# Cross-attention heads in pairs, attend and output projection lagging by one and two slots

## The chip, the core and the metric

One core of a Trainium2 chip runs the whole kernel. The metric is the device time of one execution in microseconds; the profile is of one execution, and its times count from that execution's start. TensorE is PE, its weight load PEld, VectorE DVE, ScalarE ACT, GpSimd POOL, and SyncE, which issues the loads, SP.

## The reference, cut to what matters

Two layers on x of shape (4, 256, 256). The change lies in the second layer's attention over a context and the input together:

```python
q = rms_norm((x @ wq) per head) ; k = rms_norm((x @ wk) per kv head) ; v = x @ wv
q, k = rope(q), rope(k)                      # 16 heads of 128, 4 kv heads
k_full = concat([k_ctx, k]) ; v_full = concat([v_ctx, v])   # 64 + 256 keys
scores = q @ k_full.T / sqrt(128) + mask     # own keys causal, context keys open
out = softmax(scores) @ v_full ; x = x + out @ wo
```

ahead of it stand the first layer's attention and quantized feed-forward, behind it a second attention of 16 heads and a mixture of four experts.

## The kernel before, in words

Five functions run one after the other, with all semaphores cleared and a barrier of all engines between them. `layer1_ctx_attention` is the third. Its work is 16 groups n, one for each batch and kv head, of G = 4 query heads j. Each engine has its own program, written by hand, in order, and each step waits on counting semaphores; n = 0 and n = 15 are written out, the 14 between run in a hardware loop (`Fori`). Numbers are kept in pairs of 16-bit parts, high and low: ScalarE makes the high part of a PSUM tile (`..._hi`), VectorE the rest (`..._lo`), and a product is three matmul passes.

A head goes through: `q_project` (TensorE), `q_squares` with an accumulated sum (ScalarE), `q_inv`, the inverse root (GpSimd), `q_rope` (VectorE), `rope_sum` (GpSimd), `q_turn`, four-byte transposes (TensorE), `q_hi`, `q_lo`, `score`, `row_max` and a bias for the exponential (VectorE), `exponent` and the row sums (ScalarE), `row_inv`, the normalization (192 columns by ScalarE in `prob_norm`, 320 by VectorE in `row_inv`), `prob_turn`, `prob_hi`, `prob_lo`, `attend`, `out_hi`, `out_lo`, `out_project`; after four heads `group_out` and `residual`. A slot j of group n does the turn of head j, the score of head j + 1, the projections of the next group and, in the same slot, attend of head j; the output projection is that of head j - 1. The causal mask is put into the scores by TensorE: a matmul of two 16-bit tiles, `ident_bf` and `causal_bf`, opens each accumulation. A score bank is free for the next head when the exponential has read it. Once a group, `kv_project`, `k_squares`, `k_inv`, `k_rows`, `k_sum`, `k_turn`, `k_hi`, `k_lo`, `v_hi` and `v_lo` make the next group's keys and values.

Beside this, the stage prepares the next stage's weights: SP loads four pieces of 128 KB a group into `piece`, on one semaphore, and only after the last piece of the group before has been split; `piece_hi` (ScalarE) and `split_piece` (GpSimd) scale a piece and split it in high and low.

## Time and profile before

| | us |
|---|---|
| runs, median (lowest to highest) | 835.5 (835.15 to 835.92) |
| the profiled execution | 833.94 |
| its span | 832.2 |
| context stage, layer norm to last group's copy | 68.8 to 428.6 |
| busy over the span: PE, DVE, ACT, POOL | 709.9, 668.9, 571.8, 526.3 |

The profiled execution is 1.7 us longer than its span and 1.6 us under the median. Matmuls overlap in the records, so the busy time of PE is no measure of its fullness; the chain through the engines is read from starts. In a timeline row the number in brackets is the idle time ahead of the instruction, with what ended it.

### The profile page before, as it was taken

The numbers are of one execution on the slowest core, as the hardware profiler recorded it, in microseconds if no ns is written. First come the engines' busy times: TensorE is split into PE (matmuls) and PEld (weight loads), VectorE is DVE, ScalarE is ACT, GpSimd is POOL, SyncE is SP. The second block draws the span as 40 slices with busy tenths as digits, with TensorE's granted clock in tenths as the row PEclk, the third lists the DMA queues.
The fourth block names the chain that finished last, engine by engine and source line by source line (L and its number), as shares of the span: only waits on it lengthen the run. The fifth ranks groups of instructions, "written<-read, shape, count | busy, mean of one in ns | idle before, by whom it ended". The sixth has DMA issues, their size and how long they took to land. (4 is left out here: it accounts for less than half of the span.)

```text
span 832.2 us, 25048 instructions
## 1 busy us (share of the span) xinstructions
PE 709.9 (85%) x6965; PEld 579.9 (70%) x6965; DVE 668.9 (80%) x1893; ACT 571.8 (69%) x1717; POOL 526.3 (63%) x662
## 2 busy tenths in 40 slices
PE   3424799999999999999845999999999999984787
PEld 2423677777777777777734788888888888872455
DVE  5987788888888888888867788888888888876687
ACT  6912677877788877777733677777777777773623
POOL 2711566777666766666664877777777777763223
PEclk9656999999999999999987999999999999996889
DMA  8301010000000000000013000000000000000000
GB/s 306 102 13 33 2 28 26 25 25 25 25 25 25 25 25 25 25 25 25 20 13 107 9 8 6 6 6 8 11 6 6 6 6 6 6 8 25 1 26 26
DMA packets 32429, 23.53 MB, mean 28 GB/s; under 512 B 6800, under 2 KB 30480, under 8 KB 31888
## 3 DMA queue, kind: packets, MB, share of 16 engines
q1 hardware_dynamic: 32400, 23.17, 9.5%
q8 instruction: 15, 0.25, 0.1%
q14 instruction: 14, 0.11, 0.1%
HBM read 22.11 MB, written 1.05 MB: 28 GB/s over the span
## 5 line engine op out<-in xcount | busy, mean ns | idle before, releaser
L1754 POOL TENSOR_TENSOR rope_a<-rope_a,rope_b 128x512 f32<-128x512 f32 x64 | 81.5, 1273 | 45.0 <-DVE rope_b L1632 44.8
L1408 PE MATMUL ps<-w_fqkv,hT 128*128 (+1 forms) x768 | 97.9, 278 | 1.5 <-DVE hT L247 1.5
L1747 POOL TENSOR_TENSOR rope_a<-qk_raw,tab_cos 128x512 f32<-128x512 f32 x64 | 82.3, 1285 | 22.9 <-DVE qk_raw L1616 20.8
L1022 ACT ACTIVATE prob<-ps,exp_bias,small 128x192 f32<-128x192 f32 (+1 forms) x128 | 71.2, 560 | 19.7 <-DVE exp_bias L1163 17.9
L1408 PEld LDWEIGHTS ps<-w_fqkv,hT 128*128 (+1 forms) x768 | 72.9, 99 | 12.3 <-DVE hT L247 1.9
L1272 POOL TENSOR_TENSOR rope_b<-rope_b 128x256 f32<-128x256 f32 x64 | 46.7, 729 | 50.6 <-DVE rope_b L1147 50.6
L1544 ACT ACTIVATE prob<-prob,neg_max 128x128 f32<-128x128 f32 (+1 forms) x128 | 57.2, 448 | 25.1 <-DVE neg_max L1649 23.0
L913 PE MATMUL ps<-probT,vpair 128*128 128x128 f16 (+1 forms) x768 | 64.1, 233 | 11.8 <-DVE probT L1180 10.4
L913 PEld LDWEIGHTS ps<-probT,vpair 128*128 (+1 forms) x768 | 52.8, 98 | 20.3 <-DVE probT L1180 18.0
L886 PE MATMUL ps<-kT,qkT 128*128 (+2 forms) x576 | 63.2, 238 | 0.0
L1537 ACT ACTIVATE qkT<-ps 128x512 f16<-128x512 f32 x64 | 38.2, 598 | 31.7 <-PE ps L1435 31.7
L926 PE MATMUL ps<-w_xo,oT 128*128 (+1 forms) x384 | 53.4, 274 | 1.9 <-DVE oT L1186 0.9
L1483 PE MATMUL ps<-w_fo,oT 128*128 (+1 forms) x384 | 54.1, 279 | 1.1 <-DVE oT L1669 1.1
L855 PE MATMUL ps<-w_xq_moe,hT 128*128 (+1 forms) x768 | 54.8, 221 | 0.0
L1663 DVE TENSOR_TENSOR probT<-ps,probT 128x384 f16<-128x384 f32 x64 | 35.4, 553 | 23.3 <-ACT probT L1560 23.3
L1421 PE MATMUL ps<-w_fqkv,hT 128*128 (+1 forms) x384 | 53.2, 275 | 0.0
L1553 ACT ACTIVATE prob<-prob,inv_sum 128x128 f32<-128x128 f32 (+1 forms) x128 | 51.2, 448 | 0.8 <-DVE inv_sum L1658 0.8
L1616 DVE SCALAR_TENSOR_TENSOR qk_raw<-w_xkv,ps 128x512 f32<-128x512 f32 x64 | 43.7, 682 | 7.7 <-issue 5.1
L855 PEld LDWEIGHTS ps<-w_xq_moe,hT 128*128 (+1 forms) x768 | 48.3, 99 | 1.6
L1159 DVE TENSOR_REDUCE neg_max<-ps 128x1 f32<-128x192 f32 (+1 forms) x128 | 47.9, 416 | 1.8 <-PE ps L886 0.4
L1260 POOL TENSOR_TENSOR small<-small,neg_half 128x2 f32<-128x2 f32 x64 | 45.3, 708 | 5.0
L1030 ACT ACTIVATE prob<-prob,inv_sum 128x192 f32<-128x192 f32 x64 | 29.0, 453 | 26.5 <-DVE inv_sum L1170 26.4
(230 smaller groups left out, 2180.5 us busy)
## 6 DMA issues: line engine op xcount, KB each, us to landing
w_fo<-in_L_xattn_wq SPq DMA_DIRECT2D x2, 1024.0 KB, 9.9
w_fo<-in_L_xattn_wo SPq DMA_DIRECT2D x2, 1024.0 KB, 5.6
piece<-in_L_ffn_wq SPq DMA_DIRECT2D x16, 128.0 KB, 2.2
piece<-in_L_ffn_wk SPq DMA_DIRECT2D x16, 128.0 KB, 2.2
piece<-in_L_ffn_wv SPq DMA_DIRECT2D x16, 128.0 KB, 2.3
piece<-in_L_ffn_wo SPq DMA_DIRECT2D x16, 128.0 KB, 2.2
piece<-in_L_ffn_we SPq DMA_DIRECT2D x32, 64.0 KB, 1.8
x<-in_x SPq DMA_DIRECT2D x2, 512.0 KB, 6.4
```

Of the source, the lines that this page charges most:

```text
L855: last = nc.tensor.matmul(q_rows[j % 2][:, P * t:P * t + P], hT[:, a, c, bass.ds(b * S + t * P, P)], m.w_xq[:, w, c, bass.ds(h * HD, HD)], ...
L886: last = nc.tensor.matmul(bank(2, at, at + width), m.qkT[:, j % 2, a, P * t:P * t + P], m.kT[:, n % 2, w, k0:k0 + width], start=False, sto ...
L913: last = nc.tensor.matmul(ps_o[:, o0:o0 + w_], m.vpair[:, n % 2, a, t], m.probT[:, j % 2, w, p0:p0 + w_], start=(t == 2 and i == 0), stop= ...
L926: last = nc.tensor.matmul(bank(5, 256 * t, 256 * t + 256), m.oT[:, j % 2, a, P * t:P * t + P], m.w_xo[:, w, h], start=(j == 0 and i == 0 a ...
L1022: nc.scalar.activation(m.prob[:, j % 2, a0:a1], bank(2, a0, a1), ACT.Exp, bias=m.exp_bias[:, j % 2, t:t + 1], scale=rq[:, j, t:t + 1], acc ...
L1408: last = nc.tensor.matmul(bank(j % 2, 256 * t, 256 * t + 256), hT[:, a, c, bass.ds(b * S + t * P, P)], m.w_fqkv[:, w, c, 0:2, bass.ds(h * ...
L1421: last = nc.tensor.matmul(bank(2, 256 * t, 256 * t + 256), hT[:, a, c, bass.ds(b * S + t * P, P)], m.w_fqkv[:, w, c, 2, bass.ds(h * HD, 2 ...
L1483: last = nc.tensor.matmul(bank(6, 256 * t, 256 * t + 256), m.oT[:, j % 2, a, P * t:P * t + P], m.w_fo[:, w, h], start=(j == 0 and i == 0 a ...
L1544: nc.scalar.activation(m.prob[:, j % 2, a0:a1], m.prob[:, j % 2, a0:a1], ACT.Exp, scale=-1.0, bias=m.neg_max[:, j % 2, t:t + 1], accum_out ...
L1553: nc.scalar.activation(m.prob[:, j % 2, a0:a1], m.prob[:, j % 2, a0:a1], ACT.Copy, scale=m.inv_sum[:, j % 2, t:t + 1]).then_inc(s["norm"], 1)
L1747: nc.gpsimd.tensor_tensor(m.rope_a[:, j % 2], qk_raw[j % 2], m.tab_cos[:].rearrange("p t k d -> p t (k d)"), ALU.mult).then_inc(s["ra"], 1)
L1754: nc.gpsimd.tensor_tensor(m.rope_a[:, j % 2], m.rope_a[:, j % 2], m.rope_b[:, j % 2], ALU.add).then_inc(s["rope"], 1)
```

## The change

- Heads go in pairs (jp) through q's projection, squares, rope, turn, high and low part: tiles are 512 columns instead of 256. Squares are written out by ScalarE and summed by VectorE (`q_sum`).
- In the score, the matmuls with the mask are gone; keys are laid out in 448 columns so that each half of the rows takes one run of matmuls. VectorE's `row_max` adds a mask tile as it copies the scores to `prob`, and takes the maximum in the same instruction. The exponential reads `prob` in SBUF, and the next score waits for the maximum alone.
- ScalarE normalizes both halves; VectorE's part of it is gone.
- In a slot TensorE attends the head before and projects the output of the head before that; `out_hi` and `out_lo` follow.
- Each of the four pieces has its own semaphore and is loaded as soon as the same piece of the group before is split.
- The tables of the rope are filled for both heads of a pair; the mask is built in this stage by GpSimd and kept for the next. TensorE's program has one more group (n = 14) written out. The two casts for the mask in the first function go.

```diff
-            nc.vector.tensor_copy(m.ident_bf[:], m.ident)
-            nc.vector.tensor_copy(m.causal_bf[:], m.cst("causal"))
...
-    q_rows = [bank(0, 0, 256), bank(4, 0, 256)]
+    q_rows = [bank(0), bank(4)]
...
+    halves_of_scores = ((0, 192), (192, 512))
...
-                sp.dma_start(m.piece[:, 3], wf_o[:, n]).then_inc(s["load"], 16)
+                for i, k in enumerate(("wq", "wk", "wv", "wo")):
+                    done(sp, s["wlo"], 4 * n + i - 3)
+                    if i < 3:
+                        sp.dma_start(m.piece[:, i].rearrange("p (c d) -> p c d", c=C),
+                                     wf[k][:, :, bass.ds(n * HD, HD)]).then_inc(s[f"load{i}"], 16)
+                    else:
+                        sp.dma_start(m.piece[:, 3], wf_o[:, n]).then_inc(s[f"load{i}"], 16)
...
-                sp.wait_ge(s["wlo"], 4 * n)
...
+                for t, at in ((0, 128), (1, 64), (1, 256), (2, 384)):
+                    last = nc.tensor.transpose(bank(6, at, at + P), k_a[:, t], m.ident)
...
+            def q_project(n, jp, t):
...
+                kp = 2 * n + jp
+                if t == 0:
+                    done(pe, s["ra"], kp - 1)
+                    done(pe, s["rb"], kp - 1)
+                for c in range(C):
+                    for i, (a, w) in enumerate(PASSES):
+                        last = nc.tensor.matmul(q_rows[jp][:, 256 * t:256 * t + 256],
+                                                hT[:, a, c, bass.ds(b * S + t * P, P)],
+                                                m.w_xq[:, w, c, bass.ds(h * HD, 2 * HD)],
+                                                start=(c == 0 and i == 0), stop=(c == C - 1 and i == 2))
...
+            def q_turn(n, jp):
+                kp = 2 * n + jp
+                pe.wait_ge(s["rope"], kp + 1)
+                done(pe, s["qhi"], kp)
+                done(pe, s["qlo"], kp)
+                for hp in range(2):
+                    for t in range(2):
+                        at = 256 * hp + P * t
+                        last = nc.tensor.transpose(bank(1, at, at + P), qa[jp][:, 2 * t + hp], m.ident)
                 last.then_inc(s["qT"], 1)
...
+                if j % 2 == 0:
+                    pe.wait_ge(s["qlo"], 2 * n + j // 2 + 1)
+                    pe.wait_ge(s["qhi"], 2 * n + j // 2 + 1)
...
-                done(pe, s["exp"], 2 * k)
                 done(pe, s["max"], 2 * k)
...
+                for t, (a0, a1) in enumerate(halves_of_scores):
+                    q0 = 256 * (j % 2) + P * t
                     for i, (a, w) in enumerate(PASSES):
-                        for at, k0, width in spans:
-                            last = nc.tensor.matmul(bank(2, at, at + width), m.qkT[:, j % 2, a, P * t:P * t + P],
-                                                    m.kT[:, n % 2, w, k0:k0 + width], start=False, stop=(i == 2),
-                                                    skip_group_check=True)
+                        last = nc.tensor.matmul(bank(2, a0, a1), m.qkT[:, j // 2, a, q0:q0 + P],
+                                                m.kT[:, n % 2, w, P * t:P * t + a1 - a0], start=(i == 0), stop=(i == 2),
+                                                skip_group_check=True)
...
-            def slots(n, first, last):
+            def slots(n, first, left):
                 for j in range(4):
-                    if not (last and j == 3):
+                    if j < 3 or left >= 1:
                         score(n + (j + 1) // 4, (j + 1) % 4)
                     prob_turn(n, j)
-                    if j == 0 and not last:
+                    if j == 0 and left >= 1:
                         kv_project(n + 1, 0)
-                    if not (last and j >= 2):
-                        q_turn(n + (j + 2) // 4, (j + 2) % 4)
+                    if j == 0:
+                        q_turn(n, 1)
+                    if j == 2 and left >= 1:
+                        q_turn(n + 1, 0)
+                    if j == 1 and left >= 1:
+                        kv_project(n + 1, 1)
+                    if j == 2 and left >= 1:
+                        k_turn(n + 1)
+                    if j < 3 and left >= 1:
+                        q_project(n + 1, int(j > 0), int(j != 1))
+                    if j == 3 and left >= 2:
+                        q_project(n + 2, 0, 0)
                     if not (first and j == 0):
-                        out_project(n - (j == 0), (j - 1) % 4)
-                    if j == 1 and not last:
-                        kv_project(n + 1, 1)
-                    if j == 2 and not last:
-                        k_turn(n + 1)
-                    if not last:
-                        q_project(n + 1, j)
-                    attend(n, j)
+                        attend(n - (j == 0), (j - 1) % 4)
+                    if not (first and j < 2):
+                        out_project(n - (j < 2), (j - 2) % 4)
...
+                nc.scalar.activation(m.kT[:, n % 2, 0], bank(6, 64, 512), ACT.Copy).then_inc(s["khi"], 1)
...
+            def q_squares(n, jp):
...
+                kp = 2 * n + jp
+                act.wait_ge(s["q"], kp + 1)
+                done(act, s["sqs"], kp)
+                nc.scalar.activation(squares, q_rows[jp], ACT.Square, scale=MEAN_SQ).then_inc(s["sq"], 1)
...
+            def q_hi(n, jp):
+                kp = 2 * n + jp
+                act.wait_ge(s["qT"], kp + 1)
+                done(act, s["score"], 2 * kp - 2)
+                nc.scalar.activation(m.qkT[:, jp, 0], bank(1), ACT.Copy).then_inc(s["qhi"], 1)
...
-                done(act, s["pT"], k - 1)
                 done(act, s["inv"], k - 1)
-                for t, (a0, a1) in enumerate(((0, 192), (192, 512))):
-                    nc.scalar.activation(m.prob[:, j % 2, a0:a1], bank(2, a0, a1), ACT.Exp,
+                for t, (a0, a1) in enumerate(halves_of_scores):
+                    nc.scalar.activation(m.prob[:, j % 2, a0:a1], m.prob[:, j % 2, a0:a1], ACT.Exp,
                                          bias=m.exp_bias[:, j % 2, t:t + 1], scale=rq[:, j, t:t + 1],
                                          accum_out=m.row_sum[:, j % 2, t:t + 1]).then_inc(s["exp"], 1)
...
+                for t, (a0, a1) in enumerate(halves_of_scores):
+                    nc.scalar.activation(m.prob[:, j % 2, a0:a1], m.prob[:, j % 2, a0:a1], ACT.Copy,
+                                         scale=m.inv_sum[:, j % 2, t:t + 1]).then_inc(s["norm"], 1)
...
+                act.wait_ge(s[f"load{j}"], 16 * (n + 1))
...
             def slots(n, first, last):
                 for j in range(4):
+                    if not (first and j < 2):
+                        out_hi(n - (j < 2), (j - 2) % 4)
+                    if j == 2 and not first:
+                        group_out(n - 1)
+                    piece_hi(n, j)
                     prob_hi(n, j)
-                    if j != 0 and not (last and j >= 2):
-                        q_hi(n + (j + 2) // 4, (j + 2) % 4)
-                    if j == 2 and not last:
-                        k_hi(n + 1)
                     if not (last and j == 3):
                         exponent(n + (j + 1) // 4, (j + 1) % 4)
                     if j == 0:
-                        q_hi(n, 2)
+                        q_hi(n, 1)
                     if j == 0 and not last:
                         k_squares(n + 1)
                     if j == 1 and not last:
                         v_hi(n + 1)
+                    if j == 2 and not last:
+                        q_hi(n + 1, 0)
+                        k_hi(n + 1)
                     if not (last and j == 3):
                         prob_norm(n + (j + 1) // 4, (j + 1) % 4)
-                    out_hi(n, j)
-                    if not last:
-                        q_squares(n + 1, j)
-                    if j == 0 and not first:
-                        group_out(n - 1)
-                    piece_hi(n, j)
+                    if j % 2 == 0 and not last:
+                        q_squares(n + 1, j // 2)
...
+                nc.vector.tensor_tensor(m.kT[:, n % 2, 1], bank(6, 64, 512), m.kT[:, n % 2, 0],
...
+            def q_rope(n, jp):
...
+                kp = 2 * n + jp
+                rows = q_rows[jp].rearrange("p (t d) -> p t d", t=4)
+                dve.wait_ge(s["sq"], kp + 1)
+                done(dve, s["qT"], kp - 1)
+                done(dve, s["rope"], kp)
+                nc.vector.tensor_tensor(qa[jp], rows, tabq_cos, ALU.mult).then_inc(s["ra"], 1)
+                nc.vector.tensor_tensor(halves(qb), swap_halves(rows), halves(tabq_sin), ALU.mult).then_inc(s["rb"], 1)
...
+            def q_sum(n, jp):
+                kp = 2 * n + jp
+                dve.wait_ge(s["sq"], kp + 1)
+                done(dve, s["exp"], 4 * kp - 4)
+                sums = rq[:, 2 * jp:2 * jp + 2].rearrange("p h t -> p t h")
+                nc.vector.tensor_reduce(sums, squares.rearrange("p (t h d) -> p t h d", t=2, h=2), AX.X,
+                                        ALU.add).then_inc(s["sqs"], 1)
...
                 k = 4 * n + j
                 dve.wait_ge(s["score"], k + 1)
-                for t, (a0, a1) in enumerate(((0, 192), (192, 512))):
-                    nc.vector.tensor_reduce(m.neg_max[:, j % 2, t:t + 1], bank(2, a0, a1), AX.X, ALU.max,
-                                            negate=True).then_inc(s["max"], 1)
+                done(dve, s["pT"], k - 1)
+                nc.vector.memset(m.max_gate[:], 0.0)
+                for t, (a0, a1) in enumerate(halves_of_scores):
+                    nc.vector.tensor_tensor_reduce(m.prob[:, j % 2, a0:a1], bank(2, a0, a1), m.mask[:, a0:a1], 1.0, -3e38,
+                                                   ALU.add, ALU.max,
+                                                   m.neg_max[:, j % 2, t:t + 1]).then_inc(s["max"], 1)
...
+                nc.vector.scalar_tensor_tensor(out=m.exp_bias[:, j % 2], in0=m.neg_max[:, j % 2], scalar=-1.0,
+                                               in1=rq[:, j], op0=ALU.mult, op1=ALU.mult).then_inc(s["bias"], 1)
...
-                dve.wait_ge(s["inv"], k + 1)
-                nc.vector.tensor_scalar(m.prob[:, j % 2, 192:512], m.prob[:, j % 2, 192:512],
-                                        m.inv_sum[:, j % 2, 1:2], None, ALU.mult, ALU.add,
-                                        accum_out=m.norm_sum[:, j % 2, 0:1]).then_inc(s["norm1"], 1)
...
                 for j in range(4):
                     if not (last and j == 3):
                         row_max(n + (j + 1) // 4, (j + 1) % 4)
+                    if not (first and j < 2):
+                        out_lo(n - (j < 2), (j - 2) % 4)
                     prob_lo(n, j)
-                    if not (last and j >= 2):
-                        q_lo(n + (j + 2) // 4, (j + 2) % 4)
+                    if j % 2 and not last:
+                        q_rope(n + 1, j // 2)
                     if j == 2 and not last:
-                        k_lo(n + 1)
-                    if not (last and j >= 1):
-                        q_rope(n + (j + 3) // 4, (j + 3) % 4)
+                        q_sum(n + 1, 0)
                     if not (last and j == 3):
                         row_inv(n + (j + 1) // 4, (j + 1) % 4)
-                    out_lo(n, j)
+                    if j == 0:
+                        q_lo(n, 1)
                     if j == 0 and not last:
                         k_rows(n + 1)
                     if j == 1 and not last:
                         v_lo(n + 1)
+                    if j == 2 and not last:
+                        q_lo(n + 1, 0)
+                        k_lo(n + 1)
+                    if j == 3 and not last:
+                        q_sum(n + 1, 1)
...
+            for dst, w, tab, f in ((m.tab_cos[:, :, 0], 0, cos, HD ** -0.5), (m.tab_cos[:, :, 1], 0, cos, HD ** -0.5),
...
+            def q_inv(n, jp):
...
+                sums = rq[:, 2 * jp:2 * jp + 2].rearrange("p h t -> p (h t)")
+                pool.wait_ge(s["sqs"], kp + 1)
+                nc.gpsimd.tensor_tensor(sums, sums, eps, ALU.add).then_inc(s["rq0"], 1)
+                pool.wait_ge(s["rq0"], kp + 1)
+                nc.gpsimd.tensor_tensor(sums, sums, m.neg_half[:, 0:4], ALU.pow).then_inc(s["rq"], 1)
...
+                nc.gpsimd.tensor_tensor(qa[jp], qa[jp], qb, ALU.add).then_inc(s["rope"], 1)
...
+                pool.wait_ge(s[f"load{j}"], 16 * (n + 1))
...
-                    if not (last and j >= 1):
-                        rope_sum(n + (j + 3) // 4, (j + 3) % 4)
-                    if not (last and j >= 1):
-                        q_inv(n + (j + 3) // 4, (j + 3) % 4)
-                    if j == 1 and not first:
+                    if j % 2 and not last:
+                        rope_sum(n + 1, j // 2)
+                    if j >= 2 and not last:
+                        q_inv(n + 1, j - 2)
+                    if j == 3 and not first:
                         residual(n - 1)
                     split_piece(n, j)
...
+            nc.gpsimd.memset(m.mask[:], 0.0).then_inc(s_mask, 1)
+            pool.wait_ge(s_mask, 1)
+            nc.gpsimd.tensor_copy(m.mask[:, 0:128], m.cst("causal")).then_inc(s_mask, 1)
+            nc.gpsimd.tensor_copy(m.mask[:, 384:512], m.cst("causal")).then_inc(s_mask, 1)
...
-            nc.gpsimd.memset(m.mask[:], 0.0).then_inc(s_mask, 1)
```

## Rows read from the trace of the kernel before

**Rows 1.** Windows: stretch, length, busy (x) of PE, PEld, DVE, ACT, POOL, clock, DMA

```profile
118.00:400.00 282.00, 268.71 (x3036) 222.00 (x3033) 239.01 (x708) 225.18 (x838) 196.82 (x321) 1.00 0.09 26
```

**Rows 2.** Timeline of ScalarE: start, duration, instruction, idle before it

```profile
221.54 0.51 ACT L1022 ACTIVATE prob<-ps,exp_bias,small 128x192 f32<-128x192 f32 x1 [0.19 <-DVE exp_bias L1163]
...
228.71 0.51 ACT L1022 ACTIVATE prob<-ps,exp_bias,small 128x192 f32<-128x192 f32 x1 [0.91 <-DVE exp_bias L1163]
...
234.07 0.51 ACT L1022 ACTIVATE prob<-ps,exp_bias,small 128x192 f32<-128x192 f32 x1
...
238.58 0.51 ACT L1022 ACTIVATE prob<-ps,exp_bias,small 128x192 f32<-128x192 f32 x1
...
412.23 0.51 ACT L1022 ACTIVATE prob<-ps,exp_bias,small 128x192 f32<-128x192 f32 x1 [0.42 <-DVE exp_bias L1163]
...
417.10 0.42 ACT L1047 ACTIVATE w_fqkv<-piece 128x256 f16<-128x256 f32 x1 [0.95 <-DMA piece<-in_L_ffn_wo]
...
428.62 0.60 ACT L1059 ACTIVATE qk_raw<-ps 128x512 f32<-128x512 f32 x1 [1.07 <-PE ps L926]
```

**Rows 3.** Timeline of TensorE, one trip of the loop

```profile
220.03 0.60 PE L901 MATMUL ps<-const,prob 128*128 128x128 f32 x4
...
220.47 0.72 PE L836 MATMUL ps<-w_xkv,ctxT 128*128 x6
...
222.52 0.41 PE L867 MATMUL ps<-const,rope_b 128*128 128x128 f32 x2
...
225.41 0.22 PE L882 MATMUL ps<-causal_bf,ident_bf 128*128 128x128 bf16 x1
...
225.77 0.57 PE L886 MATMUL ps<-kT,qkT 128*128 x3
```

**Rows 4.** Timeline of GpSimd, the same trip

```profile
224.32 0.20 POOL L1251 TENSOR_TENSOR small<-small 128x3 f32<-128x3 f32 x1 [1.95 <-ACT xn L980]
...
224.59 0.85 POOL L1253 TENSOR_TENSOR small<-small,neg_half 128x3 f32<-128x3 f32 x1
...
227.99 0.67 POOL L1298 TENSOR_TENSOR w_fqkv<-xn,w_fqkv 128x256 f32 x1 [0.21 <-POOL xn L1295]
```

**Rows 5.** Timeline of VectorE, the same trip

```profile
226.08 0.86 DVE L1125 SCALAR_TENSOR_TENSOR xn<-ps,small,rope_a 128x128 f32<-128x128 f32 x3
...
227.37 0.74 DVE L1159 TENSOR_REDUCE neg_max<-ps 128x1 f32<-128x192 f32 x2
...
228.15 0.53 DVE L1163 TENSOR_TENSOR exp_bias<-neg_max,small 128x2 f32<-128x2 f32 x1
...
228.60 0.68 DVE L1180 TENSOR_TENSOR probT<-ps,probT 128x512 f16<-128x512 f32 x1
...
229.20 0.41 DVE L1152 TENSOR_TENSOR qkT<-ps,qkT 128x256 f16<-128x256 f32 x1
```

**Rows 6.** Groups by form, whole span; the first is one line's min/median/max in ns

```profile
L1163 DVE TENSOR_TENSOR exp_bias<-neg_max,small x64: 160/464/615, 92.0 to 421.5; 128x2 f32<-128x2 f32 x64
...
L1173 DVE TENSOR_SCALAR_CACHE_REDUCE prob<-prob,inv_sum 128x320 f32<-128x320 f32 x64 | 35.0, 546 | 2.3
...
L1649 DVE CUSTOM_DVE_ANT_0 prob<-ps,mask 128x256 f32<-128x256 f32 x64 | 26.9, 420 | 0.0
...
L1037 ACT ACTIVATE probT<-ps 128x512 f16<-128x512 f32 x64 | 38.5, 602 | 2.8 <-PE ps L901 1.5
...
L1553 ACT ACTIVATE prob<-prob,inv_sum 128x256 f32<-128x256 f32 x64 | 31.6, 493 | 0.0
...
L1022 ACT ACTIVATE prob<-ps,exp_bias,small 128x320 f32<-128x320 f32 x64 | 38.9, 609 | 0.0
...
L1754 POOL TENSOR_TENSOR rope_a<-rope_a,rope_b 128x512 f32<-128x512 f32 x64 | 81.5, 1273 | 45.0 <-DVE rope_b L1632 44.8
...
L1796 POOL TENSOR_TENSOR small<-small,neg_half 128x4 f32<-128x4 f32 x2 | 2.2, 1108 | 0.8 <-DVE small L1700 0.8
```

**Rows 7.** Timeline of VectorE, tables ahead of the layer norm

```profile
73.07 0.48 DVE L1220 SCALAR_TENSOR_TENSOR tab_sin<-rope_a,const 128x128 f32<-128x128 f32 x2
```

177 lines of the change are left out of this document (52 added, 125 removed).

## The prediction

> **What bounds the kernel now.** I read the windows first [rows 1]: in the context stage's loop, from 118 to 400 us, TensorE is busy 268.7 of 282 us, VectorE 239.0, ScalarE 225.2, GpSimd 196.8, at a granted clock of 1.00. The matmul figure counts overlapping records, so I don't take it as a bound. By the spacing of starts in one trip of the loop I estimate the work per group of four heads at TensorE some 18.0 us, VectorE 17.6, ScalarE 15.7, GpSimd 14.7 to 15.9, and a group takes 21.19 us: the second exponential of a group starts at 221.54 and, nine groups on, at 412.23 [rows 2]. So no engine is full; a chain through all of them sets the pace. It is read off the starts of the exponentials: 7.17 us from head 1 to head 2, 5.36 to head 3, 4.51 to the next group's head 0, and the remaining 4.15 to its head 1 [rows 2]. I call these A, B, C and D.
>
> A is long because the next group's keys are made in it. TensorE turns the probabilities at 220.03, projects k from 220.47 to 222.52, and only then turns q [rows 3]; the squares of k lead to GpSimd's inverse roots, 224.32 to 225.44 [rows 4]; VectorE starts k's rope at 226.08, the row maximum at 227.37, the bias at 228.15, and that bias takes 0.53 us for two numbers a partition [rows 5]. In B and D VectorE does a bias, a low half of the probabilities, q's low half and its rope before the reciprocal that ScalarE wants.
>
> **Work removed and added.** Per group I price in start-to-start times. A 128x512 operation on VectorE holds it 0.60 us (228.60 to 229.20) and is finished after 0.68; a 128x256 one is about 0.33 [rows 5]. Rope in pairs: two 512-wide for four 256-wide, 1.20 for 1.32. Low half of q: 0.60 for 0.66. New is the sum of squares over 512 columns, put at 0.60 (bounds: 0.55, a 320-wide form [rows 6], and 0.79, the 512 columns of the row maximum between the starts at 227.37 and 228.15). The normalization of 320 columns, 0.546 us with an accumulator read, leaves VectorE [rows 6]. The masked maximum is of the form of L1649, 0.420 us for 256 columns [rows 6]; at about 1.04 ns a column the 192 and 320 come to 0.35 and 0.49, as the two reductions of now, which take 0.78 to the bias. VectorE ends at some 16.5 with the holds of the bias, from 17.6. ScalarE gains four 320-wide normalizations, and loses eight squares with accumulator reads per pair of pairs: 15.7 to about 16.4. TensorE drops two mask matmuls and three narrow ones per head, and halves the number of the projections' matmuls at twice the width: 18.0 to 17.6. GpSimd: 512-wide sums at 1.273 for two of 0.73, and the inverse roots four wide at 1.108 us [rows 6], half as often: about 14.5. These are savings in no engine that is full, so they count only where they lie on the chain.
>
> **The chain after the change**, from the order written in each engine's list. Semaphore hops are 0.03 to 0.05 us (bias ends 228.68, exponential starts 228.71).
>
> A. The turn of head 0 starts 1.12 us ahead of head 1's exponential (turn 0.60 for four transposes [rows 3], probT's copy 0.602 [rows 6] which lets the next start after 0.49, and hops). Turn 0.44, k projection 2.05, four transposes of q 0.60: 3.09. From there to GpSimd's start is 1.39 now (222.93 to 224.32), with a 256-wide copy; 512-wide it is 0.10 more: 1.49. Inverse roots 1.12 and a hop: 1.15. k rope 1.29 (226.08 to 227.37), maximum 0.78, bias 0.16 plus its hold 0.1 and a hop: 1.07. Sum 8.09, less 1.12: 6.97, now 7.17. The output's low half is no longer ahead of k's rope, since attend lags a slot; what gives the gain back in part is the wait for the inverse roots, which the old wait for the output had covered.
>
> B. VectorE is free 0.09 before the exponential starts. Output low 0.34, probability low 0.60, rope pair 1.20: 2.05. Reciprocal and hops 0.19. Then ScalarE, in order: two normalizations 0.80 (L1553 is 0.493 for 256 columns [rows 6], 0.11 less to the next start), output copy 0.27, group copy 0.48, piece 0.30, probT copy 0.49: 2.34. Sum 4.58, now 5.36. The next head's maximum and bias are ready at about 4.5 and just hidden: score no longer waits for the exponential, only for the masked copy of the scores.
>
> C. Exponential 1.10 (the PSUM form is 0.609 for 320 columns [rows 6]; reading SBUF I bound it by 0.99, a tenth less, as its 192- and 320-wide parts can hardly undercut the 0.493 for 256 columns of L1553, and by 1.20, and keep today's 1.10). Pair's q copy 0.60 and hop, q low 0.60, k low 0.61 (448 columns), hops 0.06: 3.00. Score: now 0.93 from 225.41 to the end of the last three [rows 3], with two mask matmuls and three narrow ones fewer 0.82. Maximum and hop 0.81, bias 0.16, hold 0.1, hop 0.03. Sum 4.89 with rounding, now 4.51. Here both pair-wide copies of q lie on the path, where a 256-wide one lay beside work.
>
> D. To the reciprocal as in B, 2.05 and 0.19; normalizations 0.90, turn 0.60, hops 0.06, probT copy 0.49. Sum 4.29, now 4.15.
>
> 6.97 + 4.58 + 4.89 + 4.29 = 20.73 us, against 21.19: 0.46 less a group, about 15 groups, 6.9 us.
>
> **The hold of the bias.** [Rows 6] has it between 0.160 and 0.615 us, median 0.464, over 64. The one of 228.15 ends at 228.68 [rows 5], just as a GpSimd difference of 0.67 us that began at 227.99 does [rows 4], so it is held up to the end of the GpSimd instruction beside it. The new bias also has two small SBUF inputs. By my schedule it meets GpSimd hardly in A (end of k's sum) and not in C; I take 0.1 in each, with ends 0 and 0.45 each. The Trainium skill, SBUF — State Buffer, section "SBUF: two separate sides", has VectorE and GpSimd contend for one exclusive pair of ports when VectorE reads two SBUF inputs, the later one waiting out the whole instruction of the other. By that rule, with which this row agrees, the hold could reach the whole of a pair-wide rope sum.
>
> **Outside the loop.** The tables of cosine and sine are now filled for both heads of a pair: one more 256-wide and one more two-part one, 0.34 and 0.40 [rows 7], ahead of the layer norm's application: +0.74. Before the first exponential VectorE has two ropes of 1.20 instead of three of 0.66, two sums 1.20, a 512-wide q low for two narrow, a wider k low, and the score of about 0.9, which now has nothing under it: 5.7 for 3.0, of which about 1.1 falls into VectorE's wait for v's high part: +1.6. First group and the group before the last: the unrolled one has the k projection without the slow issue of the loop (2.05 against about 1.0): −0.5, since GpSimd bounds it next. In the last group ScalarE waits 0.95 us for the piece at 417.10 [rows 2], because all four loads are let go by the last piece before; with a semaphore for each piece that wait goes. From 412.23 to the group's copy at 428.62 is 16.4; after: 4.1 + 3.6 + 7.1 for the last heads (exponential, norm, turn, copy, low, attend, copy, low, projection) and 0.3 in hand, 15.1: −1.3. In the loop the loads are waited for only now and then, so the semaphores are worth nothing there. They put four waits on SP's queue in place of one; nothing but those loads is behind them. The mask moves to this stage's GpSimd, which has nothing to do there until k's squares, and out of the next stage, where GpSimd waits for VectorE's row statistics right behind it: 0 (its three operations would be about a microsecond without that cover). The two casts in the first stage lie under VectorE's wait for TensorE's scores: 0, or a few tenths.
>
> **Sum.** −6.9 −0.5 +0.74 +1.6 −1.3 = −6.4 from the profiled execution's 833.94: 827.6. The runs' median is 1.56 above that execution: 829.
>
> **Rivals.**
> (1) GpSimd holds the bias as today, or longer. For it: the median hold of today is 0.30 us (0.464 less 0.160), and the sums are 1.27 long now [rows 6]. Against it: the split of the pieces, beside which it falls today, starts at another point. With 0.45 in A and C and one more hit of 0.45 in B the group is 21.9 us: +10 to +11, 846. It decides from 0.6 us a group. Chance 0.18, with 838 to 846.
> (2) GpSimd's own tail. In slot 3 it has rope sum 1.27, inverse roots 1.3, residual 1.27 and a split (two operations like the 0.67 at 227.99 [rows 4], and a hop) and then k's inverse roots. Counted from the exponential of head 0 it is done at 7.55, and k's squares at 7.7, so 0.2 of slack; if it is 0.5 late the 0.46 is gone and the time is 835. Chance 0.12.
> (3) The lag frees the chain altogether, and the fullest engine sets the pace, TensorE at 17.6 us: −54, about 782; halfway 808. For it, the engines' idle time; against it, ScalarE and VectorE alternate in every slot. Chance 0.07.
> (4) The forecast, 0.63; its own range is 820 (k projection issued at the pace of the v projection, no holds, the short exponential: 20.2 us) to 834.
>
> **Range and chances.** A measurement here can tell about 0.2%, 1.7 us. Rivals 2 and part of 1 above and half of 3 below: 815 to 840. Faster: 0.63 less 0.02, and 0.07: 0.68. Same 0.12. Slower 0.20.
>
> **What would show it.** Starts of exponentials by slot: 7.0, 4.6, 4.9, 4.3. In A: k's rope waiting on GpSimd's inverse roots. In C: the maximum waiting for the score, that for k low. L1163's successor near 0.26 us on average. The exponentials near 0.5 and 0.6 us. First exponential 2.3 us later than now. No DMA wait in the last group. Wrong would be: TensorE's turn of q waiting for the pair's sum on GpSimd; a hold of over 0.4; exponentials of over 0.7 us from SBUF; a k projection that is not 2 us.

## The result and the profile after

The changed kernel takes 857.14 us (median of 4 runs, 856.54 to 858.05); the kernel before, on the same chip, 835.33. The ratio is 1.029, with a 95% interval from 1.027 to 1.031. The forecast was 829, faster, with a range of 815 to 840; it is wrong in sign, and the time lies outside the range. The profiled execution has a span of 854.4 us, against 832.2.

The windows over the context loop (stretch, length, busy time of PE, PEld, DVE, ACT, POOL, granted clock) of the changed kernel:

```profile
118.00:400.00 282.00, 241.85 (x2283) 193.60 (x2281) 200.66 (x659) 218.71 (x635) 167.95 (x226) 1.00 0.08 23
```

Beside [rows 1] every engine is less busy, at the same granted clock of 1.00, VectorE by 38 us. The window holds fewer groups, 12.5 of 22.65 us instead of 13.3 of 21.19: per group ScalarE's busy time rises from 16.9 to 17.6 us, the others' falls. No engine is full: the waits grew. ScalarE's timeline (start, duration, instruction, idle time before it) shows where:

```profile
96.23 0.55 ACT L1020 ACTIVATE prob<-prob,exp_bias,small 128x192 f32<-128x192 f32 x1 [4.80 <-DVE exp_bias L1172]
...
241.16 0.55 ACT L1020 ACTIVATE prob<-prob,exp_bias,small 128x192 f32<-128x192 f32 x1 [0.95 <-DVE exp_bias L1172]
...
246.33 0.55 ACT L1020 ACTIVATE prob<-prob,exp_bias,small 128x192 f32<-128x192 f32 x1 [0.37 <-DVE exp_bias L1172]
...
252.00 0.55 ACT L1020 ACTIVATE prob<-prob,exp_bias,small 128x192 f32<-128x192 f32 x1 [0.21 <-DVE exp_bias L1172]
...
256.34 0.54 ACT L1020 ACTIVATE prob<-prob,exp_bias,small 128x192 f32<-128x192 f32 x1
...
263.81 0.55 ACT L1020 ACTIVATE prob<-prob,exp_bias,small 128x192 f32<-128x192 f32 x1 [0.95 <-DVE exp_bias L1172]
...
435.94 0.54 ACT L1020 ACTIVATE prob<-prob,exp_bias,small 128x192 f32<-128x192 f32 x1
...
452.77 0.60 ACT L1057 ACTIVATE qk_raw<-ps 128x512 f32<-128x512 f32 x1 [1.38 <-PE ps L921]
```

The exponentials at 241.16, 246.33, 252.00, 256.34 and 263.81 are those of heads 2, 3, 0, 1 and 2: B is 5.17, C 5.67, D 4.34 and A 7.47 us, a group 22.65 instead of 21.19 [rows 2] or of the forecast's 20.73. Over the whole stage: the first exponential is at 96.23 instead of 92.18 (+4.05), from there to head 1 of the last group 339.71 instead of 320.05 (+19.66), from that head to the copy of the last group 16.83 instead of 16.39 (+0.44), and everything behind takes 2.0 less. The sum is +22.2, the difference of the spans.

What A and C wait for is seen on TensorE. Its timeline in the same trip (score of head 0, turn of head 0's probabilities, k projection in two rows, turn of q):

```profile
249.84 0.87 PE L883 MATMUL ps<-kT,qkT 128*128 x6 [1.42 <-DVE kT L1133]
...
255.08 0.66 PE L896 MATMUL ps<-const,prob 128*128 128x128 f32 x4 [0.41 <-ACT prob L1029]
255.60 0.93 PE L832 MATMUL ps<-w_xkv,ctxT 128*128 x6
256.45 1.41 PE L832 MATMUL ps<-w_xkv,hT 128*128 x12
257.96 0.63 PE L867 MATMUL ps<-const,rope_b 128*128 128x128 f32 x4
```

and on VectorE, where the two low halves of C are followed by a wait for that score:

```profile
245.74 0.55 DVE L1172 SCALAR_TENSOR_TENSOR exp_bias<-neg_max,small 128x2 f32<-128x2 f32 x1
...
248.12 0.69 DVE L1157 TENSOR_TENSOR qkT<-ps,qkT 128x512 f16<-128x512 f32 x1 [0.23 <-ACT qkT L1013]
248.73 0.61 DVE L1133 TENSOR_TENSOR kT<-ps,kT 128x448 f32 x1
250.87 0.06 DVE L1165 MEMSET max_gate<- 128x1 f32 x1 [1.52 <-PE ps L883]
...
261.50 0.87 DVE L1122 SCALAR_TENSOR_TENSOR xn<-ps,small,rope_a 128x128 f32<-128x128 f32 x3 [1.46 <-POOL small L1268]
```

```profile
PEld ps L926 <- issue: 9.5, 40, 0.3
PEld ps L882 <- issue: 6.6, 27, 0.3
PEld ps L844 <- issue: 5.5, 13, 0.4
```

```profile
PEld ps L883 <- issue: 20.5, 12, 1.7
PEld ps L832 <- issue: 13.6, 14, 1.0
PEld ps L908 <- issue: 7.9, 18, 0.6
```

The three largest sum to 21.6 us before and to 42.0 after. Not all of that is on the path: the 1.7 us ahead of the score at 249.84 are mostly the wait for k's low half, which ends at 249.34, so no more than 0.50 of them can be issue. What is on the path, the experiments have to say.

### The profile page after: what moved, and what is told of

Same layout as the page of the kernel before. It is cut to its first block and busy times, and to the rows that moved or that the text cites. A ratio compares the mean times of both kernels' runs of the same rounds, so it can differ in the third digit from the quotient of the medians.

```text
span 854.4 us, 23194 instructions
## 1 busy us (share of the span) xinstructions
PE 695.8 (81%) x6277; PEld 561.7 (66%) x6277; DVE 643.1 (75%) x1894; ACT 582.3 (68%) x1525; POOL 504.2 (59%) x566
## 5 line engine op out<-in xcount | busy, mean ns | idle before, releaser
L1020 ACT ACTIVATE prob<-prob,exp_bias,small 128x192 f32<-128x192 f32 (+1 forms) x128 | 75.6, 592 | 28.7 <-DVE exp_bias L1172 28.7
L1288 POOL TENSOR_TENSOR rope_b<-rope_b,qk_raw 128x512 f32<-128x512 f32 x32 | 40.7, 1271 | 88.3 <-DVE qk_raw L1144 88.3
L883 PE MATMUL ps<-kT,qkT 128*128 (+2 forms) x384 | 54.0, 277 | 25.4 <-DVE kT L1133 23.5
L1560 ACT ACTIVATE prob<-prob,neg_max 128x128 f32<-128x128 f32 (+1 forms) x128 | 57.2, 447 | 24.8 <-DVE neg_max L1665 21.6
L1029 ACT ACTIVATE prob<-prob,inv_sum 128x192 f32<-128x192 f32 (+1 forms) x128 | 58.1, 505 | 14.6 <-DVE inv_sum L1179 13.4
L883 PEld LDWEIGHTS ps<-kT,qkT 128*128 128x128 f16 x384 | 33.8, 99 | 34.5 <-issue 25.2
L1167 DVE CUSTOM_DVE_ANT_0 prob<-ps,mask 128x192 f32<-128x192 f32 (+1 forms) x128 | 49.0, 420 | 7.7 <-issue 7.0
L1036 ACT ACTIVATE probT<-ps 128x512 f16<-128x512 f32 x64 | 38.2, 597 | 21.7 <-PE ps L896 21.4
L1184 DVE TENSOR_TENSOR probT<-ps,probT 128x512 f16<-128x512 f32 x64 | 43.7, 683 | 6.6 <-ACT probT L1036 6.6
```

The source lines that it names most:

```text
L883: last = nc.tensor.matmul(bank(2, a0, a1), m.qkT[:, j // 2, a, q0:q0 + P], m.kT[:, n % 2, w, P * t:P * t + a1 - a0], start=(i == 0), stop= ...
L1020: nc.scalar.activation(m.prob[:, j % 2, a0:a1], m.prob[:, j % 2, a0:a1], ACT.Exp, bias=m.exp_bias[:, j % 2, t:t + 1], scale=rq[:, j, t:t + 1],
L1029: nc.scalar.activation(m.prob[:, j % 2, a0:a1], m.prob[:, j % 2, a0:a1], ACT.Copy, scale=m.inv_sum[:, j % 2, t:t + 1]).then_inc(s["norm"], 1)
L1560: nc.scalar.activation(m.prob[:, j % 2, a0:a1], m.prob[:, j % 2, a0:a1], ACT.Exp, scale=-1.0, bias=m.neg_max[:, j % 2, t:t + 1], accum_out ...
```

## Experiments

Each experiment was timed in alternation with the kernel before, whose medians there were 833.1 to 834.1. Beside the changed kernel it took 835.33, so a difference from 857.14 can be off by 1 to 2 us; the ratios are free of that. Times are medians; the stretches A to D are read from the starts of the exponentials of one profiled execution, as above, and collected in the table behind the last experiment. Diffs are cut to the lines that show the idea.

**Without the pairs** (e_nopairs): the kernel before, with the lag, the masked maximum and the four semaphores; q's projection, rope, squares and copies stay one head at a time.

```diff
-            def q_project(n, jp, t):
+            def q_project(n, j):
-                nc.scalar.activation(m.qkT[:, jp, 0], bank(1), ACT.Copy)
+                nc.scalar.activation(m.qkT[:, j % 2, 0, 0:256], bank(1, 0, 256), ACT.Copy)
```

> The changed kernel with heads one by one as before the change: the lag of attend and output projection, the masked maximum on VectorE with exponential and both normalizations on ScalarE, and a semaphore for each piece stay; the pair-wide projection, squares, rope, turn and copies of q are undone. Theory P (the pair is the loss: its 512-wide q copies and the keys' copies come behind the exponential of slot 2, ahead of the next group's score): the stretch from head 3's exponential to the next group's head 0 goes from 5.67 back to some 4.5, a group to 21.0 to 21.4, the time to 830 to 838. Theory L (the lag or the masked maximum is the loss): it stays above 850.

830.71 us (827.40 to 831.27), ratio 0.995 (0.993 to 0.997). Putting the pairs on top of the rest costs 26 us (28 by the ratios); without them the change is a small gain.

**Without the lag** (e_nolag): the changed kernel with attend(n, j) in the turn's slot and the output projection one slot behind.

```diff
-                    if not (first and j == 0):
-                        attend(n - (j == 0), (j - 1) % 4)
-                    if not (first and j < 2):
-                        out_project(n - (j < 2), (j - 2) % 4)
+                    attend(n, j)
```

> The changed kernel with attend in the slot of its own head and the output projection one slot behind, as before the change; pairs, masked maximum and the pieces' semaphores stay. If the lag is what costs (two more small parts in front of each slot's maximum and probT copy), it falls below 850. If the lag helps, as the forecast had it, the wait for the output returns and it rises above 860, with a group at 23 us or more.

920.52 us, ratio 1.103 (1.099 to 1.107), 63 more than the changed kernel. VectorE waits for ScalarE's copy of the attended output, which stands behind what pairs and normalization added to ScalarE's list (total, times, longest):

```profile
DVE oT L1184 <- ACT oT L1048: 70.7, 42, 2.4
```

Not all of the 63 us is that wait. The granted clock over 118 to 400 us is 0.91 here and 1.00 in the changed kernel: some 50 of the 282 us ran at 0.50 (1.2 GHz). TensorE's work takes up to twice as long there, so by estimate up to 25 us of this window, and up to 33 of the whole loop, can be the clock's. At least some 30 us are the lag's.

**Copies ahead** (e_kfirst): the changed kernel, with q's and k's high halves ahead of head 3's exponential, and their low halves ahead of the sum of squares and the reciprocal.

```diff
                     prob_hi(n, j)
+                    if j == 2 and not last:
+                        q_hi(n + 1, 0)
+                        k_hi(n + 1)
                     if not (last and j == 3):
                         exponent(n + (j + 1) // 4, (j + 1) % 4)
```

> The changed kernel, in slot 2 alone with ScalarE's high parts of the next group's q pair and keys ahead of head 3's exponential, and VectorE's low parts of both ahead of its sum of squares and reciprocal. Order theory P: the score of the next group's head 0 starts some 1.3 us earlier after head 3's exponential, that exponential about 0.6 later: stretch C from 5.67 to 4.6 to 5.0 and a group 0.5 to 0.9 shorter, the time 844 to 850. Rival: the chain is bound elsewhere (VectorE's rope pair in slot 3), what C loses the others gain, 855 to 859.

848.30 us (847.04 to 848.82), ratio 1.017 (1.013 to 1.021): 8.8 less than the changed kernel. C falls from 5.67 to 4.59, and B grows by 0.47; the copies now stand at its end.

**TensorE's loop written out**, in the changed kernel (e_unroll_after) and in the one before (e_unroll_before). Every address is then a constant; order, waits and shapes stay.

```diff
-            with pe.Fori(1, N - 2) as n:
+            for n in range(1, N - 2):
                 slots(n, False, N - 1)
```

> The changed kernel with TensorE's loop of this stage written out with constants, the other engines' loops kept. Theory I (register arithmetic for addresses, issued behind a wait that ends late, is what the changed order has put on the chain: 0.50 us between the keys' low part and the score, 2.36 us for the k projection): both shrink, to about 0.1 and 1.1, a group by 1.0 to 1.6 us, the time to 834 to 843. Rival: the issue is no loss, or code loading takes its place: 853 to 860.

> The kernel before with TensorE's loop of this stage written out with constants. Writing it out took 22 us off the changed kernel. If the register arithmetic was as exposed before the change (k projection 2.05 us against about 1.0): a group 0.5 to 1.0 shorter, 818 to 828. If it lay beside other waits before, and the change exposed it: 832 to 836.

835.25 us (833.05 to 840.53), ratio 1.003 (1.001 to 1.005), and 826.14 us, ratio 0.990 (0.988 to 0.992). The same edit takes 21.9 us off the changed kernel and about 7 (8 by the ratio) off the one before, so some 15 of the 22 us between the two kernels go with TensorE's loop. The other 7 to 9 stay: with both loops written out the changed kernel is still the slower one. In the first of them the score of C starts at 259.86, 0.21 behind the end of k's low half (259.04 + 0.61) instead of 0.50 (only 0.29 of the 0.50 goes with the loop):

```profile
259.04 0.61 DVE L1133 TENSOR_TENSOR kT<-ps,kT 128x448 f32 x1
260.84 0.06 DVE L1165 MEMSET max_gate<- 128x1 f32 x1 [1.18 <-PE ps L883]
```

```profile
259.86 0.81 PE L883 MATMUL ps<-kT,qkT 128*128 128x192 f16 x6 [0.93 <-DVE kT L1133]
```

**Lag alone, masked maximum alone, semaphores alone** (e_lag, e_mask, e_sems), each on the kernel before.

```diff
-                    if not (first and j == 0):
-                        out_project(n - (j == 0), (j - 1) % 4)
...
-                    attend(n, j)
+                    if not (first and j == 0):
+                        attend(n - (j == 0), (j - 1) % 4)
+                    if not (first and j < 2):
+                        out_project(n - (j < 2), (j - 2) % 4)
```

```diff
-                    nc.vector.tensor_reduce(m.neg_max[:, j % 2, t:t + 1], bank(2, a0, a1), AX.X, ALU.max,
+                    nc.vector.tensor_tensor_reduce(m.prob[:, j % 2, a0:a1], bank(2, a0, a1), m.mask[:, a0:a1], 1.0, -3e38,
```

```diff
-                sp.wait_ge(s["wlo"], 4 * n)
+                    done(sp, s["wlo"], 4 * n + i - 3)
```

> The kernel before with the lag alone: attend of the head before and output projection of the one before that, output copies and the group's residual moved with them as in the change; heads one by one, mask by TensorE, one semaphore for the pieces. The kernel with everything but pairs took 830.7. If the lag is what gained there: 818 to 832. If the masked maximum gained and the lag is neutral: 833 to 837.

> The kernel before with the masked maximum alone: VectorE adds the mask as it copies the scores and takes the maximum, the exponential and both normalizations are ScalarE's, the keys lie in 448 columns, the score waits for the maximum alone; no lag, no pairs. Gain theory (score freed from the exponential, mask matmuls gone): 820 to 831. Loss theory (ScalarE has 0.44 us more of normalization on the chain of each head, 1.8 us a group, and no lag to hide it): 845 to 870.

> The kernel before with a semaphore and a load of its own for each piece. The forecast has it take the 0.95 us wait of the last group and nothing in the loop: 833 to 835, inside what can be told. Rival: waits on several semaphores cost ScalarE and GpSimd issue time in each slot, 0.05 to 0.1 us: 837 to 841.

840.25 us, ratio 1.008 (1.006 to 1.010); 850.19, ratio 1.020 (1.018 to 1.022); 833.15, ratio 1.000 (0.998 to 1.001). Lag and mask lose alone, 7 and 17 us; lag, mask and semaphores together gain 3 to 4 (e_nopairs). The waits of e_mask show the link: VectorE waits for ScalarE's copy of the attended output, which stands behind the second normalization,

```profile
DVE oT L1180 <- ACT oT L1049: 66.9, 50, 1.6
```

for 66.9 us in place of 20.2 before; in e_nopairs, with the lag, for 10.8. With the lag alone the last group's copy is at 434.72, 6.1 later than before: 1.5 are there at the first exponential, and 4.3 come between the last group's head 1 and the copy. The lag also needs the semaphores: with one semaphore for all pieces ScalarE now waits for the loads, 32.9 us in 15 waits over the stage (1.5 us in 3 before, none in e_nopairs), the longest in the last group:

```profile
420.47 0.42 ACT L1050 ACTIVATE w_fqkv<-piece 128x256 f16<-128x256 f32 x1 [3.31 <-DMA piece<-in_L_ffn_wo]
```

So a semaphore for each piece is worth nothing that can be measured on the kernel before, where it only makes the last group 0.8 us shorter up to its copy; what it is worth beside the lag was not run.

**Only the k projection's addresses constant** (e_static_k). The loop stays; the k projection reads batch 0 and group 0 in every group, so its data are other than the reference's. The expectation speaks of the v projection too; the edit covers k's alone.

```diff
+                            if part == 0:
+                                b, g = 0, 0
                             rows = m.ctxT[:, a, c, b, :] if t == 0 else hT[:, a, c, bass.ds(b * S + t * P - P, P)]
```

> The changed kernel, with the k and v projections of every group taking the rows and weights of batch 0 and group 0, so that their addresses are constants (only the data read is other: the outputs are not the reference's; the instructions, their shapes and waits are the same, and the loop stays). If addresses from registers are what makes the k projection 2.36 us, it becomes about 1.0, the stretch from head 1 to head 2 falls from 7.47 to some 6.6, and the time by 0.7 to 1.1 us for each of 15 groups: 841 to 847. If the loop itself costs (its branch, the fetching of its code), the projection stays over 2 us and the time at 857. If the projection shortens but GpSimd's inverse roots are not ready for it, the time stays within 3 us of 857.

868.58 us, ratio 1.041 (1.039 to 1.043): slower by 11, which none of the three cases had. TensorE's timeline (k projection and turn of q; then v projection, q projection, attend, score of head 3):

```profile
260.83 0.50 PE L834 MATMUL ps<-w_xkv,ctxT 128*128 128x128 f16 x6
261.16 0.83 PE L834 MATMUL ps<-w_xkv,hT 128*128 128x128 f16 x12
261.83 0.61 PE L869 MATMUL ps<-const,rope_b 128*128 128x128 f32 x4
...
267.74 0.89 PE L834 MATMUL ps<-w_xkv,ctxT 128*128 x6 [1.77 <-DVE xn L1128]
268.55 1.25 PE L834 MATMUL ps<-w_xkv,hT 128*128 x12
269.63 1.24 PE L854 MATMUL ps<-w_xq_moe,hT 128*128 x6
270.66 1.81 PE L910 MATMUL ps<-probT,vpair 128*128 128x256 f16 x12
...
273.43 0.82 PE L885 MATMUL ps<-kT,qkT 128*128 x6
```

The k projection takes 1.00 us (260.83 to 261.83) in place of 2.36, with the loop in place. So the addresses that come from the loop's counter cost it 1.36 us, not the loop, and A falls from 7.47 to 6.76, as if the loop were written out. But B grows, in most trips from 5.17 to 6.93: from the start of the v projection to head 3's score it is 5.69 us now (267.74 to 273.43), and 3.73 in the changed kernel (263.03 to 266.76). Most of that is TensorE's clock. Windows of this trip (columns as above; the granted clock is the number behind POOL's count), with the one of the whole loop first:

```profile
118.00:400.00 282.00, 237.36 (x2230) 197.10 (x2228) 192.11 (x641) 213.20 (x616) 159.55 (x216) 0.94 0.08 23
...
266.00:268.00 2.00, 0.26 (x3) 0.21 (x3) 1.95 (x9) 0.60 (x1) 1.70 (x3) 1.00 0.18 61
268.00:270.00 2.00, 2.00 (x20) 1.55 (x20) 1.97 (x7) 1.28 (x4) 0.24 (x1) 0.97 0.23 66
270.00:272.00 2.00, 2.00 (x15) 1.61 (x13) 1.15 (x5) 1.72 (x5) 1.38 (x2) 0.50 0.00 0
272.00:274.00 2.00, 2.00 (x17) 1.61 (x15) 0.40 (x1) 0.76 (x2) 1.24 (x2) 0.68 0.00 0
```

TensorE is idle for 1.77 us, starts the v projection at 267.74, and falls to 0.50 (1.2 GHz) shortly before 270; the attend of twelve matmuls takes 1.81 us. The same run has a trip, from 285.30 to 307.63, in which the clock stays at 1.00, and there attend takes 1.04:

```profile
291.41 0.92 PE L834 MATMUL ps<-w_xkv,ctxT 128*128 x6 [1.74 <-DVE xn L1128]
...
293.99 1.04 PE L910 MATMUL ps<-probT,vpair 128*128 128x256 f16 x12
...
295.75 0.82 PE L885 MATMUL ps<-kT,qkT 128*128 x6
```

From v projection to score this trip has 4.34 us, B is 5.56 and the group 22.33. So of the 1.96 us between 3.73 and 5.69 some 0.6 are there at full clock, and 1.35 are the clock's. The 0.6 are mostly the v projection itself, 1.92 us (291.41 to 293.33) in place of 1.37. The register operations that make addresses, 46 ns for most, are in the records of the sequencer (source line, window 255 to 258 of the changed kernel, its k projection; then 267.4 to 270 of this one, its v projection):

```profile
L832 PEldq FUSED_REGOPS  x17: 46/46/154, 255.3 to 257.5; - x17
L834 PEldq FUSED_REGOPS  x12: 46/46/88, 267.5 to 269.1; - x12
```

The k projection has none of them here, and the v projection had 8 in the changed kernel: a part of the work on addresses has moved from one to the other. B is 0.93 us longer than 5.56 on average over 14 groups, 13 us in all; by this estimate the kernel would take some 856 us at full clock, 1 or 2 under the changed one, and the loss of 11 us is the clock's. What brings the fall is not shown: with the loop written out TensorE is idle for 1.90 us at the same place, and the clock stays at 1.00.

**Both causes away** (e_kfirst_unroll), and **without pairs, written out** (e_nopairs_unroll): the edits of above, combined.

> Two causes are held to make up the loss of the pairs: the pair-wide copies of q and of k behind slot 2's exponential (moving them ahead took 8.9 us off), and instructions of TensorE whose addresses come from registers, issued only once a late wait has ended (writing its loop out took 21.9 us off). If they are separate, the two edits together give 857.1 - 8.9 - 21.9 = 826.3, within 2 us. If both shorten the same stretch (the copy of k's low half to the score of head 0), part of it is gained once only: 831 to 834. If with both gone another engine is next, the same 831 to 834, but then ScalarE or VectorE has no idle time left in the loop.

> The change without its pairs (lag, masked maximum, a semaphore for each piece), and TensorE's loop written out. Issue from registers costs before some 9 us; if it costs as much here, where the k projection stands in the same place behind a wait, the time is 830.7 - 9 = 822, and both kernels are beaten. If ScalarE, with 0.4 us of normalization more in each slot, sets the pace here, no more than 2 us are gained: 829 or more. If the pairs as such are worth something once issue is free, the kernel with pairs, copies ahead and loop written out is faster than this one.

831.71 us (829.54 to 833.67), ratio 0.998 (0.997 to 0.999): they don't add up, the copies are worth 3.5 once the loop is written out. And 821.75 us (819.61 to 822.41), ratio 0.985 (0.983 to 0.987), the fastest of all. In the first, A is still 6.77. GpSimd shows what is late there: the squares of k are read out by 268.47, and the inverse roots start at 269.06, without a gap behind a piece's split:

```profile
268.25 0.22 ACT L983 ACTIVATION_READ_ACCUMULATOR xn<-ps 128x1 f32 x1
```

```profile
268.43 0.67 POOL L1312 TENSOR_TENSOR w_fo<-xn,w_fo 128x256 f32 x1 [0.21 <-POOL xn L1309]
269.06 0.20 POOL L1265 TENSOR_TENSOR small<-small 128x3 f32<-128x3 f32 x1
```

**GpSimd's tail** (e_tail): e_kfirst_unroll, with a group's sum into x moved behind k's inverse roots. `early` marks groups 0 and 1, in whose list it doesn't stand.

```diff
+                    if j == 0 and not early:
+                        residual(n - 2)
-                    if j == 3 and not first:
+                    if j == 3 and last:
                         residual(n - 1)
```

> The kernel with pairs, copies ahead and TensorE's loop written out (831.7), and GpSimd's addition of a group's output to x moved from slot 3 to slot 0 of the group after, behind the inverse roots of k. In that kernel the squares of k are done at 268.34 and the inverse roots start at 269.06, right behind a split of GpSimd, in the stretch from head 1 to head 2 of 6.77 us. If GpSimd's own tail is what is left of the loss of the pairs (it was rival 2 of the prediction, given 0.12), the roots start at 268.4, the stretch falls by 0.6 to 0.7, and the time by 9 or 10 us: 822, as without pairs. If the tail is only put off (the sum of k comes later and the v projection and the next score with it), half of it: 827. If something else is late beside the roots, 831.

828.57 us (824.84 to 833.23), ratio 0.992 (0.990 to 0.995): 3 less, not 9 (the profiled execution is the slowest of the six, 833.23, but its loop is regular). Counted from head 1's exponential the roots start 0.52 earlier, at 2.60 us instead of 3.12 (268.42), but A falls only from 6.77 to 6.58. The next split has moved with them, and the bias meets it:

```profile
271.68 0.67 POOL L1312 TENSOR_TENSOR w_fqkv<-xn,w_fqkv 128x256 f32 x1 [0.21 <-POOL xn L1309]
```

```profile
271.87 0.50 DVE L1172 SCALAR_TENSOR_TENSOR exp_bias<-neg_max,small 128x2 f32<-128x2 f32 x1
```

The bias takes 0.50 us instead of 0.16, and ends at 272.37 as the split does, at 272.35. The Trainium skill, SBUF — State Buffer, section "SBUF: two separate sides", has the later of a VectorE operation with two SBUF inputs and a GpSimd one that reads SBUF wait out the other; the trace agrees, 0.34 us here, 14 times in A. A trip of the same run shows A without both: in the first one after group 0 GpSimd has no sum in its list and the bias is free, 0.16, and A is 6.24.

The stretches of one trip of the loop in each kernel, in us (the semaphores alone left out). In most kernels all trips but the first are alike within 0.1. Four are not: e_nolag (groups of 26.0 to 27.1, 26.6 on average), e_lag (A 6.95 to 7.73, group 21.30 on average), e_unroll_before (A 6.07 to 7.41, group 20.35) and e_static_k (B 5.55 to 6.94, group 23.21).

| kernel | A | B | C | D | group | time |
|---|---|---|---|---|---|---|
| before | 7.17 | 5.36 | 4.51 | 4.15 | 21.19 | 835.3 |
| forecast | 6.97 | 4.58 | 4.89 | 4.29 | 20.73 | 829 |
| after | 7.47 | 5.17 | 5.67 | 4.34 | 22.65 | 857.1 |
| e_nopairs | 6.70 | 5.56 | 4.43 | 4.05 | 20.74 | 830.7 |
| e_nolag | 7.03 | 6.02 | 8.17 | 5.38 | 26.60 | 920.5 |
| e_lag | 6.96 | 4.90 | 4.27 | 4.99 | 21.12 | 840.3 |
| e_mask | 6.79 | 6.02 | 4.40 | 5.02 | 22.23 | 850.2 |
| e_kfirst | 7.48 | 5.64 | 4.59 | 4.37 | 22.08 | 848.3 |
| e_unroll_after | 6.76 | 4.56 | 5.32 | 4.35 | 20.99 | 835.3 |
| e_unroll_before | 6.15 | 5.34 | 4.52 | 4.12 | 20.13 | 826.1 |
| e_static_k | 6.76 | 6.93 | 5.67 | 4.34 | 23.70 | 868.6 |
| e_kfirst_unroll | 6.77 | 5.47 | 4.10 | 4.36 | 20.70 | 831.7 |
| e_tail | 6.58 | 5.44 | 4.10 | 4.37 | 20.49 | 828.6 |
| e_nopairs_unroll | 6.05 | 5.55 | 4.43 | 4.03 | 20.06 | 821.8 |

## Why the prediction was wrong

The likeliest case had 0.63, and none of its rivals is what happened: rival 1 ended slower too, by holds of the bias, but stopped at 846, and of its holds one came, in B. The step that failed is the one that set TensorE's pace: the prediction took "2.05" for the k projection from the row before and let every other matmul of the loop start a hop of 0.03 to 0.05 us after its wait. That 2.05 was known to be issue and not work (its own unrolled group put it at "about 1.0"), yet the change's effect on issue was never asked for. The group came out at 22.65 us, 1.92 over the forecast's 20.73, and 1.66 of the 1.92 go when TensorE's loop is written out (20.99). The sign was wrong for a second reason: the kernel before also gets shorter written out, to 20.35 on average, so against it the change still loses 0.64 a group with no loop in either, where the forecast had a gain of 0.46. By stretch, with the terms as the prediction put them:

- **A**, 6.97 forecast, 7.47 measured. Turn 0.52 for 0.44, k projection 2.36 for 2.05, q's transposes to their copy 0.76 for 0.60, inverse roots and hop 1.33 for 1.15; the rest within 0.07, and the turn starts 0.14 earlier. Written out, A is 6.76, and what ends it then is GpSimd's tail, rival 2's mechanism: its slack was put at 0.2 and was used up as soon as TensorE was fast (without the sum in GpSimd's list A is 6.23, in the first trip of the same kernel).
- **B**, 4.58 forecast, 5.17 measured, and 4.56 with TensorE's loop written out, where the chain by way of ScalarE sets the time and was right to 0.02. In the loop "the next head's maximum and bias are ready at about 4.5 and just hidden" was the step that failed. The maximum starts at 244.94, 3.78 behind head 2's exponential (3.44 with the loop written out), and the bias is held from 245.74 to 246.29, with ScalarE idle for 0.37 before the exponential. Two things are late: head 3's score, 3.69 behind the start of the v projection in place of 3.14 written out, and the bias, by a hold of 0.39, rival 1's mechanism. The split beside it ends as it does, at 246.28:

```profile
245.61 0.67 POOL L1313 TENSOR_TENSOR w_fqkv<-xn,w_fqkv 128x256 f32 x1 [0.22 <-POOL xn L1310]
```

  Written out, the bias falls elsewhere and only 2 of 64 are held.
- **C**, 4.89 forecast (its terms as written sum to 4.92), 5.67 measured. Exponentials 1.18 for 1.10 (of the bounds 0.99 and 1.20, the upper was the nearer), k low to score 0.50 for a hop, score to maximum 1.03 for 0.82, the low halves 1.22 for 1.21, and bias to exponential 0.28 for 0.29, without the hold of 0.1 but with a longer hop. Written out, C is still 5.32: k low to score is 0.21 and score to maximum 0.98, so about 0.3 of the miss are hops to and from TensorE that were put at 0.05 or nothing, and not issue. In the forecast it was seen that pair-wide copies lie on the path here, and taking them off it is worth 8.8 us (e_kfirst). Their price was right: before, k's high half stood ahead of head 3's exponential (233.67 against 234.07), and now it stands behind. C was 4.51 with it ahead, and is 4.59 when the copies go back.
- **D**, 4.29 forecast, 4.34 measured.
- **The hold**: forecast 0.26 us a bias on average, measured 0.247, but not where it was put: the median is that of a free one, 0.161, against 0.464 [rows 6], and one in a group is held, in B. Rows of after: the bias (min/median/max in ns), and the two exponentials.

```profile
L1172 DVE SCALAR_TENSOR_TENSOR exp_bias<-neg_max,small x64: 160/161/655, 96.0 to 444.4; 128x2 f32<-128x2 f32 x64
```

```profile
L1020 ACT ACTIVATE prob<-prob,exp_bias,small 128x320 f32<-128x320 f32 x64 | 41.0, 640 | 0.0
L1020 ACT ACTIVATE prob<-prob,exp_bias,small 128x192 f32<-128x192 f32 x64 | 34.8, 544 | 28.7 <-DVE exp_bias L1172 28.7
```

- **Outside the loop.** First exponential: 2.3 later forecast, 4.05 measured; the tables cost about 1.0 for 0.74, and the score that has nothing under it makes VectorE wait 1.84 us. Last group: the wait for the piece is gone, as forecast, but heads 1 to the copy take 16.83 for 15.1 (before 16.4). With the lag, attend of two heads and projection of three stand in the last slot and behind it, where it was one and two, and one bias is held there, to 0.65 us. The mask's move was put at 0; all behind the stage is 2.0 us shorter, 0.9 of it before the next stage's first rope on GpSimd (from 8.14 to 7.26 us behind that stage's first copy).
- **The semaphores** were put at nothing in the loop, which holds for the kernel before (e_sems); with the lag they also keep ScalarE from waiting for the loads (e_lag). **No engine full** was right.

In sum the pairs cost 26.4 us (830.7 to 857.1; 28 by the ratios), of which 12.9 go with the loop, if it is taken as 21.9 (written out, with pairs) less 9.0 (written out, without). Of the other 13.5, the order of the copies accounts for 3.5 and GpSimd's tail for 3.1; 6.8 stay between e_tail and e_nopairs_unroll. In the table that is 0.53 us a group in A and 0.34 in D, less 0.44 in B and C together. Of the 0.53 the hold of the bias is 0.34, 4 to 5 us over 14 groups; the kernel in which it is away was not run, but the trip without it (6.24) agrees. Which term of D is longer with pairs was not tested. That it is addresses, and not the loop's branch or its code, is shown for the k projection alone (e_static_k). Why the pairs make issue dearer stays open in part: TensorE's sequencer has the same 79 fused register operations a trip in the changed kernel and in e_nopairs (69 before the change, where attend has 8 fewer), so their number is not the reason, and where they stand is left.

## What to carry to other kernels

A matmul whose address comes from a loop counter can carry work of the sequencer that shows as "issue", and behind a late wait it lies on the path; before a change delays or regroups such matmuls behind late waits, write the loop out once and see what is in it. When an edit makes every matmul of a stretch slower, look at the granted clock before the order of instructions. A copy that feeds the next score belongs ahead of the long operation on its engine, whatever that engine's busy share. An operation made twice as wide saves a little on its engine and can delay what stands behind it by its whole length: count it on the chain, not in the sum. A change of several parts is not the sum of them: here the lag alone loses 7 us and the masked maximum alone 17, and with the semaphores they gain 3.
